# Attention on one core: output bias added by GpSimd, three PSUM banks for the maxima and one for the value sums, the transposition of the maxima one product later

## The chip, the cores and the metric

The kernel runs on one core of one Trainium2 chip. Its time is the device time of one execution in microseconds (us); a comparison uses the median of several executions. TensorE (PE) does the matrix products, VectorE (DVE), ScalarE (ACT) and GpSimd (POOL) do the elementwise work, SyncE (SP) issues most DMAs. The engines run their own instruction streams in program order and wait for each other by semaphores. PE writes its products into PSUM, which has eight banks of 512 fp32 columns; DVE and ACT read them from there.

## The reference, cut to what matters

Two transformer layers on x of 8 batches of 512 tokens of 128 features. The change lies in the attention of the first layer:

```python
q = (x @ Wq.T + bq).reshape(b, n, H, HD)      # xn; H = 16 heads of HD = 8
k = (x @ Wk.T + bk).reshape(b, n, H, HD)
v = (x @ Wv.T + bv).reshape(b, n, H, HD)
score = jnp.einsum('bihd,bjhd->bhij', q, k)
attn = jax.nn.softmax(score / SQRT_D, axis=-1)
o = jnp.einsum('bhij,bjhd->bihd', attn, v).reshape(b, n, f)
return o @ Wo.T + bo                           # then x = x + this + ffn
...
```

## The kernel before

The kernel runs four stages: a preparation (normalisation, Q, K, V, router), the attention of layer 0, its experts, and layer 1. The attention stage runs from about 119 to 637 us of the span.

The attention goes through 8 batches. A batch has 16 heads in 4 groups of 4 heads, and 512 keys in 4 key tiles of 128. One **unit** u (0 to 15) is one key tile of one group (group u//4, tile u%4). Per unit:

- PE makes 4 **score products** (one head each, 128 keys x 512 queries, bf16, L826), ACT takes their exponentials (L671), and PE applies the values to them: 4 fp32 products on 32 columns of the array each, side by side (L838, 8 records). This step is called AV(u) below. The scores run one unit ahead of AV.
- The softmax needs each query's maximum first. PE makes 4 **max products** (128 queries x 512 keys of one head, L806) for a group two groups ahead, and DVE reduces each to one column of `mx` (L728). A group has 16 of them, spread over 4 units.
- At the first unit of a group (u = 0, 4, 8, 12) PE transposes the 16 finished columns (L813), ACT negates them (`neg_max`, L677), POOL splits them into three bf16 parts (`split`), and SP writes these as three extra rows of Q for the scores of the next group.

PE's order within unit u is: max product 0, score 0 of unit u+1, max 1, score 1, max 2, score 2, AV(u), max 3, score 3. The wait of a product for the reduction (or exponential) that last read its bank stands in front of it. The scores use three banks in turn, the max products two (`SM + hp`), the value sums two (`AVB + g // 2`, one per half of the batch, 8 units each), and one bank, MISC, holds all small things.

Around this go the ends of a batch: `evacuate` (ACT copies a finished half of the value sums out of PSUM, after the exponentials of units 0 and 8), transpositions of the halves (`transpose_out`, at u = 2 for the second half of the batch before and u = 10 for the first half), DVE's `invert` and `normalise` (u = 3 and 11), `transpose_normalised` (u = 5), the output projection of the batch before (`project`, u = 6; per 128 tokens a one-row product of ones with the bias `bo` and a product with `wo`), and `result` (DVE adds it to x at u = 7). Batches 1 to 6 run in a loop over pairs, where waits are computed in registers; batches 0 and 7 are written out. At units 8 to 15 of batch 7 there are no max products left. All orders are written out by hand; each engine's program is one function.

Of the kernel before, what the change touches and what calls it, by code (L numbers as in the profile page):

```python
# [10 lines left out]
P = 128  # L11
TT = T // P
# [57 lines left out]
def build(nc, a, out):  # L70
# [33 lines left out]
    with ctx:  # L104
# [402 lines left out]
        def attention(v_all, xf_tok, QZ, KS, VA, s_qk, scale):  # L507
# [8 lines left out]
            with stage() as (st, sem):  # L516
# [12 lines left out]
                wo, bo, one = t("wo", [P, F]), t("bo", [1, F]), t("one", [1, P])  # L529
# [9 lines left out]
                s_w, s_one = s("wo_loaded"), s("ones_set")  # L539
# [13 lines left out]
                SM, AVB, MISC = 3, 5, 7  # L553
# [7 lines left out]
                def misc(name, b, edge):  # L561

                    if edge == 0:
                        return 1 + FIRST_ORDER.index(name)
                    if edge == B:
                        return 6 + 8 * (B - 1) - 1 + ["TB", "OT", "WO"].index(name)
                    return (b - 1) * 8 + 6 + FULL_ORDER.index(name)

# [15 lines left out]
                with nc.Block() as block:  # L584
                    @block.sync
                    def _(sp):
                        sp.dma_start(wo[:, :], a["WoT"]).then_inc(s_w, 16)
                        sp.dma_start(bo[:, :], a["bo"]).then_inc(s_w, 16)
# [29 lines left out]
                    def _(pool):  # L618
# [17 lines left out]

                        nc.gpsimd.memset(w[:, :, :], 0.0).then_inc(s_wfr, 1)
                        values(0, 0, False)
# [8 lines left out]
                        for b in range(B):  # L647
                            for g in range(G):
                                if b < B - 1 or g < G - 1:
                                    split(b * 4 + (g + 1), (g + 1) % 2, b * 2 + (g + 1) // 2, b == 0 and g == 0)  # L650
                                if g == 0 and b < B - 1:
                                    values(b + 1, 1 - b % 2, b != 0)
                                for _ in range(3):
                                    if done < 2 * NT:
                                        scatter(done)
                                        done += 1
# [7 lines left out]
                    def _(act):  # L664
# [16 lines left out]
                        def evacuate(b, half, edge):  # L681
                            act.wait_ge(s_av, b * 16 + 8 * (half + 1))
                            if edge != 0:
                                if half == 0:
                                    act.wait_ge(s_full, (misc("TA", b - 1, prev(edge)) if edge != 1 else misc("TA", 0, 0)) + 1)
                                else:
                                    act.wait_ge(s_full, misc("TA", b, edge) + 1)
                            nc.scalar.copy(OA[:, half, :], ps[:, AVB + half, :]).then_inc(s_oa, 1)
# [9 lines left out]
                        def step(b, p, turn, edge):  # L698
                            for u in range(16):
                                exps(b, p, edge, u, range(3))  # L700
                                if u % 4 == 0 and not (edge == B - 1 and u == 12):
                                    g = u // 4
                                    neg_max(b * 4 + (g + 1), (g + 1) % 2, misc(f"m{u}", b, edge),
                                            not (edge == 0 and g == 0))
                                if u == 6 and edge != 0:
                                    out_T(b - 1, misc("OT", b, edge))
                                exps(b, p, edge, u, range(3, J))
                                if u == 0 and edge != 0:
                                    evacuate(b - 1, 1, prev(edge))
                                if u == 8:  # L710
                                    evacuate(b, 0, edge)
# [8 lines left out]
                    def _(dve):  # L720
                        def maxima(b, edge, g, u, which):

                            x = b * 4 + (g + 2)
                            for i in which:
# [3 lines left out]
                                nc.vector.reduce_max(mx[:, g % 2, col:col + 1], ps[:, SM + i % 2, :], AX.X).then_inc(s_mxr, 1)  # L728
# [19 lines left out]
                        def result(b, use):  # L748
                            dve.wait_ge(s_full, use + 1)
                            nc.vector.tensor_tensor(x_tok[:, span(b, TT), :], ps[:, MISC, :].rearrange("p (i f) -> p i f", f=F),  # L750
                                                    x_tok[:, span(b, TT), :], ALU.add).then_inc(s_free, 1)

                        nc.vector.memset(one[:, :], 1.0).then_inc(s_one, 1)
                        dve.wait_ge(s_w, 32)
# [36 lines left out]
                    def _(pe):  # L791
# [3 lines left out]
                        def max_products(b, p, turn, edge, g, u, which):  # L795
# [4 lines left out]
                            for i in which:  # L800
                                hp, pl, qt = i % 2, u // 2, 2 * (u % 2) + i // 2
                                k = 16 * (g + 2) + 4 * u + i
                                if not (edge == 0 and k < 2):
                                    pe.wait_ge(s_mxr, b * 64 + (k - 1))
                                q, kk = heads(p ^ over, hp, 2 * g2 + pl, 2 * KROWS)
                                nc.tensor.matmul(ps[:, SM + hp, :], q[:, qt * P:(qt + 1) * P], kk, start=True, stop=True  # L806
# [22 lines left out]
                        def apply_values(b, p, edge, u):  # L829
# [3 lines left out]
                            if u % 8 == 0 and edge != 0:  # L833
                                pe.wait_ge(s_oa, (b - 1) * 2 + (u // 8 + 1))
                            pe.wait_ge(s_pr, b * 64 + 4 * (u + 1))
                            at = 9 if g % 2 == 0 else 0
                            for j in range(J):
                                last = nc.tensor.matmul(ps[32 * j:32 * j + 32, AVB + g // 2, :],  # L838
# [28 lines left out]
                        pe.wait_ge(s_one, 1)  # L867
# [7 lines left out]
                        def step(b, p, turn, edge):  # L875
                            for u in range(16):
# [3 lines left out]
                                for n in range(4):  # L880
# [8 lines left out]
                                    if n == 0 and u % 4 == 0 and not (edge == B - 1 and u == 12):  # L889
# [860 lines left out]
```

## Time and profile before

| | us |
|---|---|
| median of 3 executions (lowest, highest) | 1229.43 (1227.75, 1230.8) |
| the profiled execution: its time, its span | 1233.06, 1231.3 |
| PE, DVE, ACT, POOL busy | 1012.6, 863.2, 719.6, 648.6 |
| L728, 512 reductions of the maxima: busy, idle before for PE | 327.6, 144.8 |
| L671, 512 exponentials: busy, idle before for PE | 283.7, 110.7 |
| L862, 64 one-row bias products: busy | 17.3 |

Times are those of one profiled execution on the chip. Busy time counts an engine's own instructions; "idle before" is the time in which the engine waited ahead of such an instruction, and the arrow names what ended the wait. A matmul's record covers its latency, so consecutive records overlap and starts tell more than durations.

### The profile page before, as it was taken

How to read it: one execution, taken by the hardware profiler on the slowest of the kernel's cores; microseconds unless marked ns; L12 is line 12 of the kernel's file. 1: busy time of each engine (PE TensorE's matmuls, PEld its weight loads, DVE VectorE, ACT ScalarE, POOL GpSimd, SP SyncE). 2: the span in 40 equal slices, each digit the busy share in tenths (PEclk: the TensorE clock that was granted, in tenths of full speed). 3: DMA queues.
4: the chain of work that ended last, by engine and by line, in shares of the span. 5: the costliest groups of instructions: out<-in, count | busy, mean ns of one | idle time of the engine just before them, and what ended most of it. 6: DMA issues, size and time to landing. Idle time of an engine off the chain costs nothing. (4 is left out here: it accounts for less than half of the span.)

```text
span 1231.3 us, 17409 instructions
## 1 busy us (share of the span) xinstructions
PE 1012.6 (82%) x4837; PEld 544.7 (44%) x4837; DVE 863.2 (70%) x1403; ACT 719.6 (58%) x1277; POOL 648.6 (53%) x608
## 2 busy tenths in 40 slices
PE   0663899999999999999958999999816899999994
PEld 0442122323232323232227666776604676677773
DVE  5456877676767676767518777776616999999993
ACT  2554266666656565656637667777505666666652
POOL 7632233232323231111215777777544999999995
PEclk9876699999989998999879999999957999999996
DMA  9262031212121212020023444444042011110000
GB/s 286 64 141 54 27 65 32 49 34 47 34 46 31 48 33 35 17 36 2 1 64 114 130 128 129 130 130 130 30 62 35 7 20 26 26 18 9 5 10 13
DMA packets 78035, 70.78 MB, mean 57 GB/s; under 512 B 14314, under 2 KB 68718, under 8 KB 77102
## 3 DMA queue, kind: packets, MB, share of 16 engines
q1 hardware_dynamic: 62510, 54.91, 17.4%
q0 software_dynamic: 13440, 14.56, 5.4%
q10 hardware_dynamic: 2016, 0.50, 0.2%
q8 instruction: 30, 0.49, 0.2%
q14 instruction: 39, 0.32, 0.1%
HBM read 50.79 MB, written 24.96 MB: 62 GB/s over the span
## 5 line engine op out<-in xcount | busy, mean ns | idle before, releaser
L728 DVE TENSOR_REDUCE mx_a<-ps 128x1 f32<-128x512 f32 x512 | 327.6, 684 | 147.9 <-PE ps L806 144.8
L671 ACT ACTIVATE PR_a<-ps 128x512 f32<-128x512 f32 x512 | 283.7, 599 | 119.1 <-PE ps L826 110.7
L806 PE MATMUL ps<-KS,QZ 96*128 96x512 bf16 x512 | 208.6, 408 | 24.5 <-DMA bo_a<-in_bo 11.0
L826 PE MATMUL ps<-QZ,KS 99*128 99x512 bf16 x512 | 198.1, 392 | 21.2 <-ACT PR_a L671 20.5
L156 POOL TENSOR_TENSOR mrow_a<-nm_a,unit_col 16x128 bf16<-16x128 f32 x32 | 12.4, 389 | 341.0 <-ACT nm_a L677 341.0
L1318 POOL TENSOR_TENSOR pv<-ex,qkv 128x2048 f32<-128x2048 f32 x32 | 150.6, 4708 | 11.8 <-ACT ex L1557 11.7
L806 PEld LDWEIGHTS ps<-KS,QZ 96*128 96x128 bf16 x512 | 50.3, 98 | 236.8 <-DVE mx_a L728 194.0
L838 PE MATMUL ps<-PR_a,VA 128*32 128x512 f32 x1024 | 139.1, 616 | 0.7 <-ACT PR_a L671 0.7
L971 POOL TENSOR_TENSOR w_lo_e<-raw_e,w_hi_e 128x512 fp32r<-128x512 f32 x69 | 89.2, 1307 | 67.8 <-ACT w_hi_e L999 67.4
L1639 PE MATMUL ps<-prod,ident 128*128 128x256 f32 x512 | 114.2, 381 | 8.1 <-issue 7.5
L977 POOL DMA_INDIRECT ytok<-yt_e,dest_e x92 | 94.2, 1024 | 31.5 <-issue 24.0
L1639 PEld LDWEIGHTS ps<-prod,ident 128*128 128x128 f32 x512 | 96.0, 190 | 24.1 <-issue 11.5
L1115 PE MATMUL ps<-x_hi_e,w_hi_e 128*128 128x512 f32 x184 | 79.5, 432 | 18.7 <-DVE h_e L1065 18.7
L1437 DVE TENSOR_REDUCE o<-pv 128x128 f32<-128x2048 f32 x32 | 72.3, 2258 | 12.7 <-POOL pv L1318 12.7
L1065 DVE SCALAR_TENSOR_TENSOR h_e<-ps,bias_e,act_a_e 128x512 f32<-128x512 f32 x92 | 68.6, 746 | 15.0 <-ACT act_a_e L1017 14.4
L826 PEld LDWEIGHTS ps<-QZ,KS 99*128 99x128 bf16 x512 | 50.7, 100 | 63.6 <-ACT PR_a L671 39.9
L1038 ACT CAST h_hi_e<-h_e 128x512 fp32r<-128x512 f32 x92 | 57.0, 620 | 36.5 <-DVE h_e L1065 36.5
L1102 DVE TENSOR_TENSOR h_lo_e<-h_e,h_hi_e 128x512 fp32r<-128x512 f32 x92 | 74.2, 807 | 0.1
L1117 PE MATMUL ps<-x_hi_e,w_lo_e 128*128 128x512 f32 x184 | 73.2, 398 | 0.0
L1116 PE MATMUL ps<-x_lo_e,w_hi_e 128*128 128x512 f32 x184 | 72.9, 396 | 0.0
L643 POOL DMA_INDIRECT xs<-xf_tok,place x64 | 62.7, 979 | 16.4 <-issue 16.4
L161 DVE TENSOR_TENSOR prod<-ps,qkv 128x1792 f32<-128x1792 f32 x32 | 63.2, 2014 | 5.4 <-ACT qkv L1536 5.4
(238 smaller groups left out, 1807.2 us busy)
## 6 DMA issues: line engine op xcount, KB each, us to landing
QZ<-qscr SPq DMA_DIRECT2D x96, 64.0 KB
xs<-in_blank SPq DMA_DIRECT2D x1, 6072.0 KB, 23.9
xt_e<-xs SPq DMA_DIRECT2D x23, 264.0 KB, 3.9
raw_e<-in_W1a SPq DMA_DIRECT2D x23, 256.0 KB, 2.9
raw_e<-in_W1b SPq DMA_DIRECT2D x23, 256.0 KB, 3.3
raw_e<-in_W SPq DMA_DIRECT2D x23, 256.0 KB, 3.6
x_tok<-ytok POOLq DMA_DIRECT2D x16, 256.0 KB, 5.0
qscr<-part_p SPq DMA_DIRECT2D x16, 192.0 KB, 2.8
```

Source lines behind the costliest of these rows:

```text
L671: nc.scalar.activation(PR[:, u % 2, j, :], ps[:, pos % 3, :], ACT.Exp, scale=scale).then_inc(s_pr, 1)
L728: nc.vector.reduce_max(mx[:, g % 2, col:col + 1], ps[:, SM + i % 2, :], AX.X).then_inc(s_mxr, 1)
L806: nc.tensor.matmul(ps[:, SM + hp, :], q[:, qt * P:(qt + 1) * P], kk, start=True, stop=True).then_inc(s_mxp, 1)
L826: nc.tensor.matmul(ps[:, pos % 3, :], k[:, kt * P:(kt + 1) * P], q, start=True, stop=True).then_inc(s_sc, 1)
L838: last = nc.tensor.matmul(ps[32 * j:32 * j + 32, AVB + g // 2, :], VA[:, p, kt * H + 4 * j + g, at:at + 32], PR[:, u % 2, j, :], start=(g ...
L971: nc.gpsimd.tensor_tensor(w_lo[s % NB][:, n, :], raw[s % 2][:, n, :], w_hi[s % NB][:, n, :].bitcast(FP32), ALU.subtract).then_inc(s_wlo, 1)
L977: nc.gpsimd.indirect_dma_start(out=ytok[:, :], out_offset=bass.IndirectOffsetOnAxis(ap=dest[:, s % 4, i:i + 1], axis=0), in_=yt[:, s % 2, ...
L1102: nc.vector.tensor_tensor(h_lo[:, ft, :], h32[:, ft % 2, :], h_hi[:, ft, :].bitcast(FP32), ALU.subtract).then_inc(s_lo, 1)
L1115: nc.tensor.matmul(out, hi, m_hi, start=start, stop=False)
L1117: return nc.tensor.matmul(out, lo, m_hi, start=False, stop=stop)
L1318: nc.gpsimd.tensor_tensor(pv[:, k, :].rearrange("p (h d g) -> p h d g", d=D, g=H), ex[:, j % 2, k, :].rearrange("p (h g) -> p h g", g=H).u ...
L1639: last = nc.tensor.matmul(ps[:, SC, k * HH:(k + 1) * HH], ident[:, :], prod[:, j % 2, k, d * HH:(d + 1) * HH], start=d == 0, stop=d == D - 1)
```

## The change

The bias `bo` is loaded as a tile of 128 equal rows, and POOL adds it to the rows of x of each batch, at group 1 of that batch, ahead of three scatters; the one-row products and their `ones` tile go, and `result` waits for POOL. The banks are dealt anew: the max products use three banks in turn, the value sums one. A max product now waits for the reduction three before it; as 64 products per batch don't divide by three, the first product of each 64 (it comes at u = 8) waits for the one just before it. `evacuate` moves ahead of the third exponential of units 0 and 8, and AV(0) and AV(8) wait for the evacuation of the half before. The transposition of the maxima follows score 1 of its unit, not score 0.

```diff
-                s_w, s_one = s("wo_loaded"), s("ones_set")
+                s_w, s_xb = s("wo_loaded"), s("bias_added")
-                SM, AVB, MISC = 3, 5, 7
+                SM, AVB, MISC = 3, 6, 7
+                def max_bank(g, u, i):
+                    return SM + (16 * ((g + 2) % 4) + 4 * u + i) % 3
...
-                        sp.dma_start(bo[:, :], a["bo"]).then_inc(s_w, 16)
+                        sp.dma_start(bo[:, :], a["bo"].to_broadcast([P, F])).then_inc(s_w, 16)
...
+                        def add_bias(b):
+                            rows = x_tok[:, span(b, TT), :]
+                            nc.gpsimd.tensor_tensor(rows, rows, bo[:, :].unsqueeze(1).to_broadcast([P, TT, F]), ALU.add).then_inc(s_xb, 1)
...
                         nc.gpsimd.memset(w[:, :, :], 0.0).then_inc(s_wfr, 1)
+                        pool.wait_ge(s_w, 32)
...
+                                if g == 1:
+                                    add_bias(b)
...
-                            nc.scalar.copy(OA[:, half, :], ps[:, AVB + half, :]).then_inc(s_oa, 1)
+                            nc.scalar.copy(OA[:, half, :], ps[:, AVB, :]).then_inc(s_oa, 1)
...
-                                exps(b, p, edge, u, range(3))
+                                exps(b, p, edge, u, range(2))
+                                if u == 0 and edge != 0:
+                                    evacuate(b - 1, 1, prev(edge))
+                                if u == 8:
+                                    evacuate(b, 0, edge)
+                                exps(b, p, edge, u, range(2, 3))
...
                             dve.wait_ge(s_full, use + 1)
+                            dve.wait_ge(s_xb, b + 1)
...
-                                if not (edge == 0 and k < 2):
-                                    pe.wait_ge(s_mxr, b * 64 + (k - 1))
+                                if not (edge == 0 and k < 3):
+                                    pe.wait_ge(s_mxr, b * 64 + k - {0: 0, 1: 3, 2: 3}.get(k % 64, 2))
...
-                            if u % 8 == 0 and edge != 0:
-                                pe.wait_ge(s_oa, (b - 1) * 2 + (u // 8 + 1))
+                            if u % 8 == 0 and not (edge == 0 and u == 0):
+                                pe.wait_ge(s_oa, b * 2 + u // 8)
...
-                                nc.tensor.matmul(ps[:, MISC, at], one[:, :], bo[:, :], start=True, stop=False)
-                                last = nc.tensor.matmul(ps[:, MISC, at], oT[:, at], wo[:, :], start=False, stop=True)
+                                last = nc.tensor.matmul(ps[:, MISC, at], oT[:, at], wo[:, :], start=True, stop=True)
...
-                                    if n == 0 and u % 4 == 0 and not (edge == B - 1 and u == 12):
+                                    if n == 1 and u % 4 == 0 and not (edge == B - 1 and u == 12):
                                         transpose_max(b * 4 + g, g, misc(f"m{u}", b, edge))
```

PE at unit 8 of a batch in the loop, right after AV(7), before the change (L806 are max products, L826 scores, L813 the transposition of the maxima; the waits are for semaphores of the names in brackets):

```order
L806 MATMUL ps<-KS,QZ 128x512 [waits max_taken_a]
L826 MATMUL ps<-QZ,KS 128x512 [waits probs_ready_a]
L799 ISA
L804 REGISTER_ALU [waits qk_loaded0]
L806 MATMUL ps<-KS,QZ 128x512 [waits max_taken_a]
L826 MATMUL ps<-QZ,KS 128x512 [waits probs_ready_a]
L810 ISA
L812 REGISTER_ALU [waits max_taken_a]
L813 MATMUL ps<-ident,mx_a 16x128 [waits misc_bank_free_a]
```

The same place after the change, where L816 are the max products, L836 the scores and L823 the transposition:

```order
L816 MATMUL ps<-KS,QZ 128x512 [waits max_taken_a]
L836 MATMUL ps<-QZ,KS 128x512 [waits probs_ready_a]
L809 ISA
L814 REGISTER_ALU [waits qk_loaded0]
L816 MATMUL ps<-KS,QZ 128x512 [waits max_taken_a]
L836 MATMUL ps<-QZ,KS 128x512 [waits probs_ready_a]
L814 REGISTER_ALU
L816 MATMUL ps<-KS,QZ 128x512 [waits max_taken_a]
L836 MATMUL ps<-QZ,KS 128x512 [waits probs_ready_a]
L820 ISA
L822 REGISTER_ALU [waits max_taken_a]
L823 MATMUL ps<-ident,mx_a 16x128 [waits misc_bank_free_a]
```

One more max product and one more score stand ahead of the transposition, so seven products follow AV(7) down to and with it, where there were five.

ACT at unit 0 of a batch in the loop, from the second exponential (L671) on, before the change (L677 is `neg_max`, L688 the evacuation):

```order
L671 ACTIVATE PR_a<-ps 128x512 [waits scores_ready_a]
L670 REGISTER_ALU
L671 ACTIVATE PR_a<-ps 128x512 [waits scores_ready_a]
L674 ISA
L676 REGISTER_ALU [waits misc_bank_full_a]
L677 ACTIVATE nm_a<-ps 16x128 [waits max_parts_ready_a]
L678 REGISTER_ALU
L670 REGISTER_ALU [waits neg_max_ready_a,values_applied_a]
L671 ACTIVATE PR_a<-ps 128x512 [waits scores_ready_a]
L682 ISA
L687 ISA [waits values_applied_a]
L688 COPY OA_a<-ps 128x512 [waits misc_bank_full_a]
```

And after the change, where L681 are the exponentials, L687 `neg_max` and L698 the evacuation:

```order
L681 ACTIVATE PR_a<-ps 128x512 [waits scores_ready_a]
L692 ISA
L697 ISA [waits values_applied_a]
L698 COPY OA_a<-ps 128x512 [waits misc_bank_full_a]
L680 REGISTER_ALU [waits values_applied_a]
L681 ACTIVATE PR_a<-ps 128x512 [waits scores_ready_a]
L684 ISA
L686 REGISTER_ALU [waits misc_bank_full_a]
L687 ACTIVATE nm_a<-ps 16x128 [waits max_parts_ready_a]
L688 REGISTER_ALU
L680 REGISTER_ALU [waits neg_max_ready_a,values_applied_a]
L681 ACTIVATE PR_a<-ps 128x512 [waits scores_ready_a]
```

The evacuation, with its wait for the value sums, has moved from behind the fourth exponential to between the second and the third, ahead of `neg_max`.

## Rows read from the trace of the kernel before

**Rows 1.** Busy time by stretch: PE, PEld, DVE, ACT, POOL, granted clock, DMA share, GB/s.

```profile
360.00:420.00 60.00, 55.17 (x288) 16.63 (x288) 41.95 (x70) 37.62 (x72) 18.88 (x29) 1.00 0.17 41
```

**Rows 2.** Timeline, batch 2, AV(9) to AV(10): start, us, engine, line, operation.

```profile
301.10 1.06 PE L838 MATMUL ps<-PR_a,VA 128*32 128x512 f32 x8
...
302.10 0.39 PE L806 MATMUL ps<-KS,QZ 96*128 96x512 bf16 x1
...
302.53 2.48 DVE L728 TENSOR_REDUCE mx_a<-ps 128x1 f32<-128x512 f32 x4 [0.82 <-PE ps L806]
...
302.75 2.37 ACT L671 ACTIVATE PR_a<-ps 128x512 f32<-128x512 f32 x4 [0.94 <-PE ps L826]
302.77 0.38 PE L826 MATMUL ps<-QZ,KS 99*128 99x512 bf16 x1
303.27 0.10 PEld L806 LDWEIGHTS ps<-KS,QZ 96*128 96x128 bf16 x1 [0.63 <-DVE mx_a L728]
...
304.41 1.07 PE L838 MATMUL ps<-PR_a,VA 128*32 128x512 f32 x8
```

**Rows 3.** Timeline, batch 2, AV(11) to AV(12), with the transposed maxima between.

```profile
308.00 1.06 PE L838 MATMUL ps<-PR_a,VA 128*32 128x512 f32 x8
...
310.25 0.27 PE L813 MATMUL ps<-ident,mx_a 128*16 128x128 f32 x1 [0.20 <-DVE mx_a L728]
...
311.01 1.57 ACT L671 ACTIVATE PR_a<-ps 128x512 f32<-128x512 f32 x3 [0.19 <-PE ps L826]
...
311.66 0.39 PE L826 MATMUL ps<-QZ,KS 99*128 99x512 bf16 x1 [0.48 <-ACT PR_a L671]
...
311.98 0.63 PE L838 MATMUL ps<-PR_a,VA 128*32 128x512 f32 x3
```

**Rows 4.** Timeline of PE, batch 1, AV(6) to AV(8), with the projection.

```profile
225.71 1.07 PE L838 MATMUL ps<-PR_a,VA 128*32 128x512 f32 x8
...
227.24 0.48 PE L862 MATMUL ps<-bo_a,one_a 1*128 1x128 f32 x2
...
230.47 0.38 PE L806 MATMUL ps<-KS,QZ 96*128 96x512 bf16 x1
...
232.18 1.06 PE L838 MATMUL ps<-PR_a,VA 128*32 128x512 f32 x8
...
236.17 1.06 PE L838 MATMUL ps<-PR_a,VA 128*32 128x512 f32 x8
```

**Rows 5.** Timeline, ACT and POOL, around AV(0) of batch 2.

```profile
264.14 0.58 ACT L688 COPY OA_a<-ps 128x512 f32<-128x512 f32 x1
...
265.35 1.03 POOL L156 TENSOR_TENSOR VA<-v_all,unit_col 128x512 f32<-128x512 f32 x1
```

**Rows 6.** Timeline of POOL, batch 2, the split of group 1's maxima.

```profile
277.81 0.39 POOL L156 TENSOR_TENSOR mrow_a<-nm_a,unit_col 16x128 bf16<-16x128 f32 x1 [7.73 <-ACT nm_a L677]
```

**Rows 7.** Timeline, start of the stage.

```profile
121.05 1.04 PE L806 MATMUL ps<-KS,QZ 96*128 96x512 bf16 x2 [11.05 <-DMA bo_a<-in_bo]
121.77 11.04 DVE L728 TENSOR_REDUCE mx_a<-ps 128x1 f32<-128x512 f32 x16 [2.34 <-PE ps L806]
```

**Rows 8.** Timeline of PE, the last projection, behind batch 7.

```profile
629.94 0.79 PE L862 MATMUL ps<-bo_a,one_a 1*128 1x128 f32 x2
```

**Rows 9.** Timeline of PE, AV(6) and AV(8) of batches 2 and 7.

```profile
286.03 1.07 PE L838 MATMUL ps<-PR_a,VA 128*32 128x512 f32 x8
...
297.80 0.64 PE L838 MATMUL ps<-PR_a,VA 128*32 128x512 f32 x4
...
593.71 1.07 PE L838 MATMUL ps<-PR_a,VA 128*32 128x512 f32 x8
...
606.73 0.64 PE L838 MATMUL ps<-PR_a,VA 128*32 128x512 f32 x4
```

**Rows 10.** Busy time by stretch, columns as in group 1, behind batch 1's projection.

```profile
292.00:293.00 1.00, 1.00 (x4) 0.26 (x3) 0.84 (x2) 0.64 (x2) 0.00 (x0) 0.50 0.00 0
```

More of the change, by code:

```diff
@@ L528, in attention @@
                 mrow = t("mrow", [16, 2, 3, P], BF16)
-                wo, bo, one = t("wo", [P, F]), t("bo", [1, F]), t("one", [1, P])
+                wo, bo = t("wo", [P, F]), t("bo", [P, F])
                 NW = 9 * F // BLK
@@ L707, in step @@
                                 exps(b, p, edge, u, range(3, J))
[L708 to L711, printed above, removed]
                         pipelined(act, B, 2, 1, 1, step)
@@ L727, in maxima @@
                                 dve.wait_ge(s_mxp, n + 1)
-                                nc.vector.reduce_max(mx[:, g % 2, col:col + 1], ps[:, SM + i % 2, :], AX.X).then_inc(s_mxr, 1)
+                                nc.vector.reduce_max(mx[:, g % 2, col:col + 1], ps[:, max_bank(g, u, i), :], AX.X).then_inc(s_mxr, 1)
                         def rows():
@@ L749, in result @@
                             dve.wait_ge(s_full, use + 1)
+                            dve.wait_ge(s_xb, b + 1)
                             nc.vector.tensor_tensor(x_tok[:, span(b, TT), :], ps[:, MISC, :].rearrange("p (i f) -> p i f", f=F),
                                                     x_tok[:, span(b, TT), :], ALU.add).then_inc(s_free, 1)
-                        nc.vector.memset(one[:, :], 1.0).then_inc(s_one, 1)
-                        dve.wait_ge(s_w, 32)
                         for g in (-2, -1):
@@ L802, in max_products @@
                                 k = 16 * (g + 2) + 4 * u + i
-                                if not (edge == 0 and k < 2):
-                                    pe.wait_ge(s_mxr, b * 64 + (k - 1))
+                                if not (edge == 0 and k < 3):
+                                    pe.wait_ge(s_mxr, b * 64 + k - {0: 0, 1: 3, 2: 3}.get(k % 64, 2))
                                 q, kk = heads(p ^ over, hp, 2 * g2 + pl, 2 * KROWS)
-                                nc.tensor.matmul(ps[:, SM + hp, :], q[:, qt * P:(qt + 1) * P], kk, start=True, stop=True
+                                nc.tensor.matmul(ps[:, max_bank(g, u, i), :], q[:, qt * P:(qt + 1) * P], kk, start=True, stop=True
                                                  ).then_inc(s_mxp, 1)
@@ L837, in apply_values @@
                             for j in range(J):
-                                last = nc.tensor.matmul(ps[32 * j:32 * j + 32, AVB + g // 2, :],
+                                last = nc.tensor.matmul(ps[32 * j:32 * j + 32, AVB, :],
                                                         VA[:, p, kt * H + 4 * j + g, at:at + 32], PR[:, u % 2, j, :],
@@ L861, in project @@
                                 at = slice(i * P, (i + 1) * P)
-                                nc.tensor.matmul(ps[:, MISC, at], one[:, :], bo[:, :], start=True, stop=False)
-                                last = nc.tensor.matmul(ps[:, MISC, at], oT[:, at], wo[:, :], start=False, stop=True)
+                                last = nc.tensor.matmul(ps[:, MISC, at], oT[:, at], wo[:, :], start=True, stop=True)
                             last.then_inc(s_full, 1)
                         pe.wait_ge(s_w, 32)
-                        pe.wait_ge(s_one, 1)
                         for u in range(4):
```

## The prediction

> **What bounds the kernel now.** I read the busy time by stretch first. In a minute of the attention stage without disturbance [rows 1] PE is busy 55.2 of 60 us, DVE 42.0 and ACT 37.6, at a granted clock of 1.00. So PE looks nearly full, but its records overlap, and the timeline says more. I list the starts of AV(u) over the whole stage and go through the stretches between them, which I call intervals.
>
> A plain interval takes 3.31 us (301.10 to 304.41) [rows 2]. PE starts max 3 of the unit 1.00 after AV (302.10), and three products later it is at 302.77, so a product that waits for nothing costs 0.223. DVE starts its reduction 0.43 after the product (302.53) and had been idle for 0.82: while AV ran, PE gave it nothing, since with two banks it could be only two products ahead. Then it turns round: PE waits 0.63 for DVE at 303.27, which is 0.74 after that reduction started, and again before max 2. DVE's four reductions take 2.48 and ACT's four exponentials 2.37, both below 3.31. Neither engine is full: PE and DVE starve each other in turn, because two banks don't bridge AV.
>
> At the first unit of a group the interval is 3.98 [rows 3], and another loop sets it: AV, max 3, its reduction, the transposition (2.25 after AV), ACT's negation, exponential 3 of the unit, score 2 of the next (0.65 after that exponential started), AV (0.32 after the score). From the transposition to AV it is 1.73. More banks don't shorten this loop.
>
> **The change part by part.** I walk along PE with the gaps above, AV at 0.
>
> *Three banks, plain intervals.* Now a product waits for the reduction three before it. If PE waits for nothing, max 3 starts at 1.00, the other seven of its eight products follow at 0.223, and the next AV 0.32 after the last: 1.00 + 1.56 + 0.32 = 2.88. DVE needs 2.48 and ACT 2.37 within that, so both follow. PE itself becomes the bound. The tightest wait: max 2, at 1.00 + 6 x 0.223 = 2.34, needs the reduction of max 3, which starts at 1.43 and releases at 1.43 + 0.74 = 2.17. Gain 0.43 each. There are 55 such intervals (10 in batch 0, 7 in each of batches 1 to 6, 3 in batch 7): **-23.7**. In 14 intervals with transposed value sums (behind u = 2 and u = 10) part of today's wait is covered by those transpositions; the gain lies between 0 and 0.43, I take 0.25, nearer to the plain one: **-3.5**.
>
> *Projection.* From AV(6) to the first one-row product are 1.53, the eight products take 3.23, 0.404 each, and the interval 6.47 [rows 4]. Four remain: 1.53 + 1.62 to max 0, five products of 0.223, 0.32: 4.58. Gain 1.89, in 7 batches: **-13.2**. The eighth projection stands alone at the end of the stage, each pair of records 0.79 long [rows 8]; nothing covers it, so its four one-row products are worth 1.6 to 3.2, and I take 3.0, nearer to the row of that place: **-3.0**.
>
> *Transposition one product later, first of 64, evacuation.* The transposition is now the seventh product behind AV: 1.00 + 6 x 0.223 = 2.34 instead of 2.25; +0.09 in 15 intervals (into u = 4 and u = 12). Into u = 0 the evacuation stands ahead of exponential 2: it waits for AV's end (1.06), takes 0.58 [rows 5], so the exponential starts at 1.64 and releases score 1 at 2.29; the transposition follows at 2.51, +0.26 in 7 intervals and once in batch 7 at u = 8. Into u = 8 of the other batches max 0 is the first of 64 and waits for the reduction just ahead: 1.00 + 0.43 + 0.74 = 2.17, and the transposition four products behind it starts at 3.06: +0.81, 7 times. In all **+9.2**. The new wait of AV(0) and AV(8) for the evacuation costs nothing more, as AV waits for exponential 3, which ACT now takes behind it.
>
> *Unchanged.* Between AV(5) and AV(6) ACT's copy `out_T` still stands between two exponentials, and score 0 of the next batch still waits for the last exponential of this one; neither chain holds a max bank.
>
> *Start.* The first 32 reductions run at 0.69 (11.04 for 16) [rows 7], against 0.62 in rows 2; if three banks let them, **-2.2**. The stage's first product waits for `bo`, which now is 128 rows instead of one. Cost between 0 and 2.3 (DVE's wait from its readiness to the first product, in which a whole load and a product lie; at worst one more such load). I take **+0.5**, near the lower end, since `wo`, as large as the new `bo`, already lands within that same wait. The Trainium skill ("VectorE: DVE Perf Modes", section on the TRN2 errata) puts a VectorE instruction from PSUM at 120 cycles plus the elements; its estimate for 512 at 0.96 GHz is 0.66, by which this item would be -1.0 instead of -2.2. The trace's own 0.62 is a little lower, and it decides.
>
> *POOL.* `add_bias` is a sum of 128x512; a POOL product of that size takes 1.03 [rows 5], twice that if two full operands count. POOL waits 7.73 for the next maxima [rows 6], so it is hidden; uncovered, the eight would cost 8. `result` comes 18 units after its `add_bias` and won't wait.
>
> Sum: -23.7 - 3.5 - 13.2 - 3.0 + 9.2 - 2.2 + 0.5 = **-35.9**.
>
> *Clock.* In four of the seven projections within the batches the granted clock falls to 0.50 (1.2 GHz) near their end, while PE is fully busy with these fp32 products [rows 10]. From AV(6) to AV(8) an undisturbed batch takes 10.46 [rows 4], the first with the drop 11.77, the last 13.02 [rows 9], the two others as the last: 1.3 + 3 x 2.56 = 9.0. The drops come when the eight products, 3.23 long, are nearly done; the new projection is half as long. I take them as gone: **-9.0**, and keep 0 as the other end.
>
> Together -44.9. Off the profiled execution's own 1233.06 this is 1188; it lies 3.6 above the median of 1229.43, and off that it is 1184.5. The result is a median, so I forecast **1185**.
>
> **The rivals.**
> (1) The clock drops stay, in these projections or elsewhere. For it: they follow the fp32 products, of which half remain. Against: the three undisturbed projections ran all eight without one. Time 1194.
> (2) The lookahead yields half. PE's loop has a register step ahead of most products; rows 2 show it keeping 0.223 over four products, never over eight. If other small waits bring a plain interval to 3.1, 12 are lost: 1197, and 1206 with the drops. Faster batches also leave the loads of the next batch's Q and K less time before unit 8: some 3 us of it (three plain gains and the projection's) go per batch.
> (3) Slower: PE's clock falls within the batches. Place: the wait of 1.2 us that PE still has behind each transposition (1.73 less score 2's 0.32 and one product), now beside three cycling banks. At 1.2 GHz a PE-bound interval would be twice 2.88, so each costs 2.88 more, and the gain is gone from 16 of the 128 intervals on; with a quarter of them the time would be 1277. Against it: rows 1 hold such waits, and 0.63 in every plain interval, at a clock of 1.00. The Trainium skill speaks for it ("TensorE: Matmul & The Clock Gate", section on psum-queue depth-cycling): kernels that cycle through PSUM banks idle in small pieces and their clock swings. By that rule, the trace so far disagrees, as two cycling banks ran at 1.00.
> (4) The change does little because the group loop of rows 3 rules everywhere. Then plain intervals would already take 3.98, which they don't; I give it nothing.
>
> **How the numbers follow.** The forecast gets 0.50, and for itself 1176 to 1192 (the open ends above: the transposed sums 3.5 either way, `bo` 2, the drops partly). Rival 1 gets 0.20, rival 2 0.24, rival 3 0.06. The range from 1174 to 1207 leaves out most of rival 3 and the tails. This kernel's measurement can tell a change of about 0.3% from none, 3.7 us. All but rival 3 end far on the faster side: faster 0.93, same 0.02, slower 0.05.
>
> **What would show it.** Plain intervals of 2.9 with no wait of PE for DVE, and DVE idle before each max 3; a PE busy share near full. Intervals into u = 4, 8, 12, 0 of about 4.1, 4.8, 4.1, 4.2. Four fp32 products in the projection and an interval of 4.6, without a fall of the clock. One last projection shorter by 3. The forecast is wrong if PE's gaps between waiting-free products grow over a run of eight, if max products still wait in plain intervals, or if the clock falls in new places.

## The result and the profile after

| kernel | median us | lowest to highest |
|---|---|---|
| before | 1230.12 | 1227.75 to 1233.26 (4 runs) |
| after | 1182.86 | 1181.91 to 1185.84 (4 runs) |

The ratio is 0.962, with an interval from 0.9596 to 0.9644: the change is faster by 47 us. The profiled execution took 1183.37 us over a span of 1181.6. Its page says of the engines and of the costliest groups:

```profile
PE 962.7 (81%) x4773; PEld 540.6 (46%) x4773; DVE 860.0 (73%) x1402; ACT 707.1 (60%) x1277; POOL 660.8 (56%) x616
...
L739 DVE TENSOR_REDUCE mx_a<-ps 128x1 f32<-128x512 f32 x512 | 323.6, 682 | 111.2 <-PE ps L816 111.1
L681 ACT ACTIVATE PR_a<-ps 128x512 f32<-128x512 f32 x512 | 269.8, 602 | 94.6 <-PE ps L836 86.8
```

What DVE and ACT still wait for is PE. The busy time by stretch (PE, PEld, DVE, ACT, POOL, granted clock, DMA share, GB/s) of the same 60 us as [rows 1] looks hardly different:

```profile
360.00:420.00 60.00, 53.98 (x309) 17.58 (x307) 46.20 (x77) 39.73 (x78) 20.37 (x30) 1.00 0.19 42
```

PE's busy time is 54.0 where it was 55.2, at the same clock, but 309 records of products stand in these 60 us where 288 stood. The busy share of an engine whose records overlap tells little; the intervals tell. This is the timeline of the plain interval of [rows 2], AV(9) to AV(10) of batch 2 (start, us, engine, line, operation, idle time before):

```profile
289.89 1.06 PE L848 MATMUL ps<-PR_a,VA 128*32 128x512 f32 x8
...
290.89 0.39 PE L816 MATMUL ps<-KS,QZ 96*128 96x512 bf16 x1
...
291.32 2.48 DVE L739 TENSOR_REDUCE mx_a<-ps 128x1 f32<-128x512 f32 x4 [0.36 <-PE ps L816]
291.54 2.06 ACT L681 ACTIVATE PR_a<-ps 128x512 f32<-128x512 f32 x4 [0.78 <-PE ps L836]
...
292.43 0.38 PE L836 MATMUL ps<-QZ,KS 99*128 99x512 bf16 x1
...
292.74 1.06 PE L848 MATMUL ps<-PR_a,VA 128*32 128x512 f32 x8
```

From 290.89 to 292.43 PE starts eight products without a wait, 1.54 for seven gaps, 0.22 each, and the next AV 0.31 later: 2.85 in all. PE's wait of 0.63 for a reduction is gone, and DVE has 0.36 to spare where it had 0.82.

The projection of batch 1, AV(6) to AV(7), beside [rows 4]:

```profile
221.65 1.07 PE L848 MATMUL ps<-PR_a,VA 128*32 128x512 f32 x8
...
223.09 1.05 PE L872 MATMUL ps<-wo_a,oT_a 128*128 128x128 f32 x8
...
223.98 0.38 PE L816 MATMUL ps<-KS,QZ 96*128 96x512 bf16 x1
...
225.38 0.16 PEld L848 LDWEIGHTS ps<-PR_a,VA 128*32 128x32 f32 x8 [0.43 <-ACT PR_a L681]
```

The four products (each recorded in two passes, so x8) take 0.89, from 223.09 to 223.98: 0.22 each. The interval is 3.73 where it was 6.47.

Into u = 8 of batch 2, AV(7) to AV(8), the kernel has lost time:

```profile
282.25 1.06 PE L848 MATMUL ps<-PR_a,VA 128*32 128x512 f32 x8
...
283.39 0.58 ACT L698 COPY OA_a<-ps 128x512 f32<-128x512 f32 x1 [0.81 <-PE ps L848]
...
284.43 0.39 PE L816 MATMUL ps<-KS,QZ 96*128 96x512 bf16 x1 [0.57 <-DVE mx_a L739]
...
285.31 0.27 PE L823 MATMUL ps<-ident,mx_a 128*16 128x128 f32 x1
...
286.73 0.39 PE L836 MATMUL ps<-QZ,KS 99*128 99x512 bf16 x1 [0.93 <-ACT PR_a L681]
...
287.05 1.06 PE L848 MATMUL ps<-PR_a,VA 128*32 128x512 f32 x8
```

The first of 64 starts 2.18 behind AV, the transposition 3.06 behind it, and the interval is 4.80 (3.99 before). Into u = 0 it is 4.40 (4.07), into u = 4 4.14 (4.07), into u = 12 4.05 (3.98).

The granted clock is 1.00 in all projections within the batches now, but it falls in two other places, behind PE's wait of 1.22 into u = 8 of batch 1 and at the same place of batch 5, where the wait is 1.00. First the timeline of PE in batch 1, then the busy time by stretch:

```profile
230.15 0.45 PE L836 MATMUL ps<-QZ,KS 99*128 99x512 bf16 x1 [1.22 <-ACT PR_a L681]
...
230.53 1.94 PE L848 MATMUL ps<-PR_a,VA 128*32 128x512 f32 x8
```

```profile
231.00:232.00 1.00, 1.00 (x8) 0.00 (x0) 0.00 (x0) 0.56 (x2) 0.89 (x1) 0.50 0.00 0
```

AV itself takes 1.94 instead of 1.06 at the lower level (1.2 GHz), and the interval behind u = 8 takes 4.36 (4.43 in batch 5) where others have 2.85. The interval into u = 8 of batch 1 is 5.15 where the odd batches 3 and 5 have 4.88 and 4.87; as the clock fell at 230.3, these 0.3 lie ahead of the fall, in a longer wait of PE for ACT. At the start of the stage the clock is at 0.50 until 151.8, and the first two intervals take 5.40 and 3.06.

The start, which answers to [rows 7]:

```profile
118.04 0.42 SPq L591 DMA_DIRECT2D bo_a<-in_bo  x1
...
120.96 3.19 PE L816 MATMUL ps<-KS,QZ 96*128 96x512 bf16 x6 [12.52 <-DMA bo_a<-in_bo]
...
132.16 8.46 DVE L739 TENSOR_REDUCE mx_a<-ps 128x1 f32<-128x512 f32 x14 [0.90 <-PE ps L816]
```

From the issue of `bo` to PE's first product 2.92 pass (1.44 before); the reductions run at 0.60 (8.46 for 14).

**Where the 49.7 us between the two spans lie.** AV(0) of batch 0 to AV(15) of batch 7 went from 475.39 to 433.91: -41.5. AV(15) to the last copy of the stage's end went from 13.24 to 8.96: -4.3. From the issue of the load of `wo` to AV(0): -0.7. The stage itself began 1.6 earlier, and what lies behind it is 1.7 shorter; neither is touched by the change, and their size changes between profiles. The 41.5 come out of the intervals: 55 x -0.46 (plain) = -25.3, 14 x -0.31 = -4.3, 7 x -2.74 (projection) = -19.2, +9.8 for the boundaries into u = 0, 4, 8 and 12, +0.5 for one wait for the load of K in batch 0, +0.3 for the longer wait for ACT in batch 1, -9.0 for the clock in the projections, +3.1 for it behind u = 8, +2.8 for it at the start: -41.3, within 0.2 of the whole.

### The profile page after: what moved, and what is told of

It is laid out like the page before. It is cut to its first block and busy times, and to the rows that moved or that the text cites. A ratio compares the mean times of both kernels' runs of the same rounds, so it can differ in the third digit from the quotient of the medians.

```text
span 1181.6 us, 17326 instructions
## 1 busy us (share of the span) xinstructions
PE 962.7 (81%) x4773; PEld 540.6 (46%) x4773; DVE 860.0 (73%) x1402; ACT 707.1 (60%) x1277; POOL 660.8 (56%) x616
## 5 line engine op out<-in xcount | busy, mean ns | idle before, releaser
L739 DVE TENSOR_REDUCE mx_a<-ps 128x1 f32<-128x512 f32 x512 | 323.6, 682 | 111.2 <-PE ps L816 111.1
L681 ACT ACTIVATE PR_a<-ps 128x512 f32<-128x512 f32 x512 | 269.8, 602 | 94.6 <-PE ps L836 86.8
L836 PE MATMUL ps<-QZ,KS 99*128 99x512 bf16 x512 | 195.8, 388 | 39.2 <-ACT PR_a L681 38.6
L816 PE MATMUL ps<-KS,QZ 96*128 96x512 bf16 x512 | 204.4, 402 | 17.0 <-DMA bo_a<-in_bo 12.5
L816 PEld LDWEIGHTS ps<-KS,QZ 96*128 96x128 bf16 x512 | 50.5, 99 | 180.0 <-DVE mx_a L739 105.7
L836 PEld LDWEIGHTS ps<-QZ,KS 99*128 99x128 bf16 x512 | 50.1, 99 | 102.9 <-ACT PR_a L681 64.5
```

What stands on the lines that cost most here:

```text
L681: nc.scalar.activation(PR[:, u % 2, j, :], ps[:, pos % 3, :], ACT.Exp, scale=scale).then_inc(s_pr, 1)
L739: nc.vector.reduce_max(mx[:, g % 2, col:col + 1], ps[:, max_bank(g, u, i), :], AX.X).then_inc(s_mxr, 1)
L816: nc.tensor.matmul(ps[:, max_bank(g, u, i), :], q[:, qt * P:(qt + 1) * P], kk, start=True, stop=True).then_inc(s_mxp, 1)
L836: nc.tensor.matmul(ps[:, pos % 3, :], k[:, kt * P:(kt + 1) * P], q, start=True, stop=True).then_inc(s_sc, 1)
```

## Experiments

My theory was the sum of the prediction as the traces had corrected it: three banks give the plain intervals, the bias products cost far more than a product's 0.22, and the transposition one product later is a loss. The table has the intervals by kernel, in us; each ratio is to the kernel before, run beside it. Into u = 8 the value is that of the even batches 2 to 6; in several kernels the odd ones take 0.07 to 0.09 more, and batches 0, 1 and 7 stand apart.

| kernel | median | ratio, interval | plain | into u = 4 | into u = 8 | into u = 0 | projection |
|---|---|---|---|---|---|---|---|
| before | | | 3.31 | 4.07 | 3.99 | 4.07 | 6.47 |
| after | 1182.86 | 0.962, 0.9596 to 0.9644 | 2.85 | 4.14 | 4.80 | 4.40 | 3.73 |
| two banks | 1215.33 | 0.9889, 0.9861 to 0.9916 | 3.31 | 4.44 | 4.36 | 4.44 | 4.04 |
| bias only | 1201.99 | 0.9776, 0.9749 to 0.9802 | 3.31 | 4.06 | 3.98 | 4.07 | 4.04 |
| bias, 128 rows | 1208.70 | 0.9827, 0.9806 to 0.9848 | 3.31 | 4.07 | 3.98 | 4.06 | 4.93 |
| bias, one wide row | 1213.59 | 0.9861, 0.9832 to 0.9889 | 3.31 | 4.07 | 3.99 | 4.07 | 5.28 |
| transposed early | 1170.99 | 0.952, 0.9502 to 0.9537 | 2.85 | 4.07 | 4.36 | 4.06 | 3.74 |
| evacuation behind | 1176.44 | 0.9585, 0.9566 to 0.9604 | 2.85 | 4.14 | 4.79 | 4.14 | 3.74 |
| free bank at the wrap | 1181.63 | 0.9617, 0.9601 to 0.9633 | 2.85 | 4.14 | 4.36 | 4.41 | 3.74 |
| bias load off the start | 1181.52 | 0.9599, 0.9574 to 0.9624 | 2.85 | 4.13 | 4.80 | 4.42 | 3.74 |
| all four | 1165.57 | 0.9473, 0.9456 to 0.949 | 2.85 | 4.07 | 3.98 | 4.07 | 3.74 |

**Two banks** (the changed kernel, its max products in two banks again).

```diff
-                    return SM + (16 * ((g + 2) % 4) + 4 * u + i) % 3
+                    return SM + i % 2
...
-                                    pe.wait_ge(s_mxr, b * 64 + k - {0: 0, 1: 3, 2: 3}.get(k % 64, 2))
+                                    pe.wait_ge(s_mxr, b * 64 + (k - 1))
```

> The changed kernel with the max products in two banks again (one bank stays empty), all else as changed. Theory: the third bank is what lets PE run through a plain interval, so plain intervals go back from 2.85 to 3.31 and the 14 with transposed value sums from 3.28 to about 3.59, +29 us; into u = 8 the wait of the first of 64 products goes, 8 times about 0.7, -6. Time about 1206. Rival: the gain came from the other parts (evacuation moved, one bank for the value sums, the transposition later); then plain intervals stay at 2.85 and the time is near 1183.

The plain interval is back at 3.31 and the time 32 us above the changed kernel's: the third bank is what gives the plain intervals. It is 9 us more than expected, as the boundaries into u = 4, 8 and 12 came out some 0.3 longer: with two banks the later transposition costs 0.37 into u = 4, with three 0.07.

**Bias only** (the kernel before, with the bias added by POOL and no one-row products; banks and order as before).

```diff
-                                nc.tensor.matmul(ps[:, MISC, at], one[:, :], bo[:, :], start=True, stop=False)
-                                last = nc.tensor.matmul(ps[:, MISC, at], oT[:, at], wo[:, :], start=False, stop=True)
+                                last = nc.tensor.matmul(ps[:, MISC, at], oT[:, at], wo[:, :], start=True, stop=True)
...
+                                if g == 1:
+                                    add_bias(b)
```

> The kernel before with the bias part alone: GpSimd adds it, no one-row products, banks and orders as before. Theory: without the alternation of one-row and full products the four left take 0.22 each and not 0.40, so the interval with the projection falls from 6.47 to about 4.0, 7 times 2.4 = 17, the last projection saves 4.3, the longer load of the bias costs 1.5: about 1210, and down to 1201 if the four clock drops inside the projections go. Rival (the forecast's price of 0.40 for each product left): 7 times 1.6 and 3 at the end, 1217, or 1208 without the drops; the interval is then 4.85.

The projection interval falls by 2.43 to 4.04, and no clock falls are left within the batches. That is 7 x 2.43 + 9.0 = 26.0 of the 28 us; a price of 0.40 for each product that stays, which would have given 4.85, is refuted.

**Bias, 128 rows** (the kernel before, with 128 equal bias rows times a tile of 1/128, so that all eight products have one shape).

```diff
-                wo, bo, one = t("wo", [P, F]), t("bo", [1, F]), t("one", [1, P])
+                wo, bo, one = t("wo", [P, F]), t("bo", [P, F]), t("one", [P, P])
...
-                        sp.dma_start(bo[:, :], a["bo"]).then_inc(s_w, 16)
+                        sp.dma_start(bo[:, :], a["bo"].to_broadcast([P, F])).then_inc(s_w, 16)
...
-                        nc.vector.memset(one[:, :], 1.0).then_inc(s_one, 1)
+                        nc.vector.memset(one[:, :], 1.0 / P).then_inc(s_one, 1)
```

> The kernel before, whose bias products have 128 rows (1/128 times 128 equal rows of the bias) in place of one; their number stays eight. Theory (the change between one row and 128 rows is what costs, not the product): eight products take about 8 x 0.22 = 1.8 us and not 3.2, the interval about 5.0, 7 times 1.45 and 3 at the end less 1.5 for the load: about 1218, less if clock drops go. Rival (a fp32 product with weights of its own costs 0.40 whatever its rows): interval 6.47, time 1231.

Timeline of PE in its projection of batch 1:

```profile
227.38 0.39 PE L862 MATMUL ps<-bo_a,one_a 128*128 128x128 f32 x2
227.60 0.39 PE L863 MATMUL ps<-wo_a,oT_a 128*128 128x128 f32 x2
227.83 0.39 PE L862 MATMUL ps<-bo_a,one_a 128*128 128x128 f32 x2
...
229.17 0.38 PE L806 MATMUL ps<-KS,QZ 96*128 96x512 bf16 x1
```

Eight products of 128 rows start 0.22 apart, 1.79 together where the mixed eight took 3.23, and the clock does not fall. So neither the number of products nor their columns made them slow.

Each product has a load of its weights (PEld), and the records of these loads show where the alternation costs. In the kernel before, the load starts only with its product, here the first one of 128 rows in batch 1:

```profile
227.65 0.30 PEld L863 LDWEIGHTS ps<-wo_a,oT_a 128*128 128x128 f32 x2
227.66 0.49 PE L863 MATMUL ps<-wo_a,oT_a 128*128 128x128 f32 x2
```

With 128 rows throughout it starts 0.11 ahead of its product:

```profile
227.49 0.30 PEld L863 LDWEIGHTS ps<-wo_a,oT_a 128*128 128x128 f32 x2
227.60 0.39 PE L863 MATMUL ps<-wo_a,oT_a 128*128 128x128 f32 x2
```

So it is in all eight projections of either kernel: at each change between one row and 128 rows the load starts no earlier than 0.03 ahead of its product. Eight such changes make 1.44 (3.23 less 1.79), an estimate of 0.18 each.

**Bias, one wide row** (the kernel before, with one one-row product of 512 columns ahead of the four products of 128 rows: the same rows and columns, with one change of shape in place of seven).

```diff
-                                nc.tensor.matmul(ps[:, MISC, at], one[:, :], bo[:, :], start=True, stop=False)
-                                last = nc.tensor.matmul(ps[:, MISC, at], oT[:, at], wo[:, :], start=False, stop=True)
+                            nc.tensor.matmul(ps[:, MISC, :], one[:, :], bo[:, :, :].rearrange("p i f -> p (i f)"), start=True, stop=False)
...
+                                last = nc.tensor.matmul(ps[:, MISC, at], oT[:, at], wo[:, :], start=False, stop=(i == TT - 1))
```

> The kernel before, with one one-row bias product of 512 columns ahead of the four 128-row products instead of one of 128 columns ahead of each: the same columns of the same shapes, but one change of shape per projection instead of eight (a bias row four times as long is loaded for it). Theory, that it is the change between one-row and 128-row products that cost: 512 columns at 0.22 us per 128 are 0.88, four 128-row products 0.9, so a projection interval of 4.9 to 5.1 us as with 128-row bias products, no clock drops in the projections, and 1230 - 7 x 1.5 - 9 - 1.5 = 1209 us. Rival, that the one-row product itself is slow whatever stands beside it (0.81 per pair less 0.22, so 0.59 per 128 columns): 4 x 0.59 + 0.9 = 3.25, the projection interval stays at 6.4, the clock falls in it as before, and the time stays at 1230 us.

```profile
224.17 1.12 PE L860 MATMUL ps<-bo_a,one_a 1*128 1x512 f32 x2
...
225.22 1.16 PE L863 MATMUL ps<-wo_a,oT_a 128*128 128x128 f32 x8
...
226.22 0.38 PE L806 MATMUL ps<-KS,QZ 96*128 96x512 bf16 x1
```

On this timeline the one-row product takes 1.05 (0.26 per 128 columns) and the four others 0.25 each down to the next max product: 2.05 for what cost 3.23 in turn. The clock does not fall within the batches. The interval of 5.28 lies nearer to the theory's 4.9 to 5.1 than to the rival's 6.4, but above it, and so does the time. Two changes of shape are left, into the one-row product and out of it, and at both the weight load starts with its product; at 0.18 each they make the 0.35 by which 5.28 exceeds the 4.93 of the run with 128 rows. So of the bias products' price of 2.43, 1.54 (6.47 less 4.93) goes with the alternation and 0.89 (4.93 less 4.04) with the products being there at all. All four falls of the clock are gone in each of the three runs; as the projections are shorter in all three, they don't part the alternation from the length.

**Transposed early** (the changed kernel, with the transposition behind score 0 again).

```diff
-                                    if n == 1 and u % 4 == 0 and not (edge == B - 1 and u == 12):
+                                    if n == 0 and u % 4 == 0 and not (edge == B - 1 and u == 12):
```

> The changed kernel with the transposition of the maxima back in its old place, behind score 0. Theory: it was delayed by the later place only, since PE idles over 1 us behind it anyway: into u = 4 and 12 0.08 less each (15 times), into u = 8 0.44 less (7 times), into u = 0 about 0.3 less: -6 us, about 1177. Rival: at the old place PE waits for the reduction and the two products behind it come late for what follows; then intervals into u = 4, 8, 12 grow and the time is 1183 or more.

It is 12 us faster than the changed kernel, twice what was expected. In the two profiles the intervals at the boundaries give 6.8 of it. The other part, 5.5, is the clock: there is no fall within the batches, and at the start it reaches full level 0.8 behind AV(0) instead of 5.9.

**Evacuation behind** (the changed kernel, with the evacuation behind the third exponential).

```diff
-                                exps(b, p, edge, u, range(2))
+                                exps(b, p, edge, u, range(3))
                                 if u == 0 and edge != 0:
                                     evacuate(b - 1, 1, prev(edge))
                                 if u == 8:
                                     evacuate(b, 0, edge)
-                                exps(b, p, edge, u, range(2, 3))
```

> The changed kernel with the evacuation of the value sums one exponential later, behind the third one of units 0 and 8 (still ahead of the negated maxima). Theory: ahead of the third exponential it holds score 1 and so the transposition into u = 0; behind it, it lies in ACT's wait for the transposition. Intervals into u = 0 go from 4.40 to about 4.15, 7 times, into u = 8 nothing as the first of 64 products rules there: -2 us, about 1181. Rival: the evacuation now delays the negated maxima and the fourth exponential, so that AV(0) comes later: 1183 or more.

Into u = 0 0.26 are won, exactly the term of the prediction; into u = 8 nothing in the even batches, since the wrap sets that interval (in the odd ones 0.08, in batch 1 0.36, where the longer wait for ACT is gone, and in batch 7 0.33, where there is no first of 64). The median is 6.4 below the changed kernel's where 2 were expected, but the intervals of the ratios overlap, and in this profile the stage began 4.8 earlier, which the edit does not touch. The clock falls around u = 8 of batch 0, from 168.9 to 179.2, where PE had waited 1.57 for the load of K and 0.91 for ACT; it does not fall in batches 1 to 7.

**Free bank at the wrap** (the changed kernel; the last of the 64 max products takes the bank that leaves the first of the next 64 a free one).

```diff
-                    return SM + (16 * ((g + 2) % 4) + 4 * u + i) % 3
+                    r = 16 * ((g + 2) % 4) + 4 * u + i
+                    return SM + (1 if r == 63 else r % 3)
...
-                                    pe.wait_ge(s_mxr, b * 64 + k - {0: 0, 1: 3, 2: 3}.get(k % 64, 2))
+                                    pe.wait_ge(s_mxr, b * 64 + k - {0: 3, 1: 1, 2: 3, 63: 1}.get(k % 64, 2))
```

> The changed kernel with another dealing of the three banks where the count of 64 ends: product 63 of a batch takes the bank of product 61, so the first of the next 64 waits for no fresh reduction and the second only for the one two before. Theory: into u = 8 the transposition starts at about 2.61 behind AV and not at 3.06; intervals of 4.80 and 4.88 become about 4.36 and 4.44, 7 times -0.44 = -3, and the clock drops of the changed kernel, which follow PE's longest waits there, go too, up to -3.5: 1176 to 1180. Rival: the loads of the next batch's Q and K end the wait at u = 8, not the bank; then those intervals stay.

Into u = 8 of batches 2 to 6 the interval falls from 4.80 to 4.36 or 4.44 as the theory has it. In batch 1 it is 4.94: there the load of K holds the second max product for 0.43, which is the rival's wait. The falls of the clock in batches 1 and 5 are gone, but not because the wait ahead of them is: PE's wait for ACT in batch 1 is the same 1.22, and AV behind it takes 1.07.

```profile
230.06 0.39 PE L837 MATMUL ps<-QZ,KS 99*128 99x512 bf16 x1 [1.22 <-ACT PR_a L682]
...
230.38 1.07 PE L849 MATMUL ps<-PR_a,VA 128*32 128x512 f32 x8
```

A new fall stands behind u = 8 of batch 0, where PE waits 0.80 for the load of K and 0.91 for ACT; in the changed kernel it waits 1.07 and 0.91 there and the clock stays. The median is not apart from the changed kernel's.

**Bias load off the start** (the changed kernel; PE and POOL wait for `wo` and `bo` only where they use them).

```diff
-                        pe.wait_ge(s_w, 32)
                         for u in range(4):
                             max_products(0, 0, lambda o=0: 0, 0, -2, u, range(4))
...
                             max_products(0, 0, lambda o=0: 0, 0, -1, u, range(4))
+                        pe.wait_ge(s_w, 32)
```

> The changed kernel in which TensorE waits for the loads of Wo and of the bias only ahead of the first scores, and GpSimd only ahead of its first sum with the bias, not at the start of the stage. Theory: the load of the bias as 128 rows holds the first max product for about 3 us in the changed kernel (issued at 118.04, product at 120.96), so 3 us go: about 1180. Rival: the loads of Q and K of batch 0 hold the first product anyway; then nothing changes.

```profile
118.58 0.38 SPq L590 DMA_DIRECT2D wo_a<-in_WoT  x1
118.62 5.56 PE L817 MATMUL ps<-KS,QZ 96*128 96x512 bf16 x10 [9.21 <-PEq L119]
```

On this timeline PE starts with the stage, 0.04 behind the issue of the first load, and AV(0) follows that issue by 25.0 instead of 28.3. The 3.3 us are not to be told apart in the medians; the clock falls again at u = 8 of batches 1 and 5, at the same places as in the changed kernel.

**All four** (the changed kernel with the four edits above together).

```diff
-                                    if n == 1 and u % 4 == 0 and not (edge == B - 1 and u == 12):
+                                    if n == 0 and u % 4 == 0 and not (edge == B - 1 and u == 12):
...
+                    return SM + (1 if r == 63 else r % 3)
```

> The changed kernel with all four: transposition in its old place, evacuation behind the third exponential, the other dealing of banks at the end of 64, and the waits for Wo and the bias later. Theory: intervals into u = 4, 8, 12 and 0 all at 3.98 to 4.07, which is 1 + 6 + 1 + 2 us less than the changed kernel in all, 3 us less at the start, no clock drops (3.5): about 1167. Rival: what the single changes gain is the same wait counted twice; then it stays near the 1171 of the early transposition alone.

The timeline into u = 8 of batch 2:

```profile
272.05 1.07 PE L849 MATMUL ps<-PR_a,VA 128*32 128x512 f32 x8
...
274.29 0.27 PE L824 MATMUL ps<-ident,mx_a 128*16 128x128 f32 x1 [0.20 <-DVE mx_a L740]
...
275.71 0.39 PE L837 MATMUL ps<-QZ,KS 99*128 99x512 bf16 x1 [0.48 <-ACT PR_a L683]
...
276.03 1.07 PE L849 MATMUL ps<-PR_a,VA 128*32 128x512 f32 x8
```

The transposition is 2.24 behind AV, as in [rows 3], and the interval 3.98. All boundaries are back at their length before the change but one (into u = 8 of batch 0, 4.55 where it was 3.90, as PE waits 0.78 for the load of K), the plain intervals and the projection keep what was won, and the clock does not fall within the batches. It is 17 us faster than the changed kernel, near the theory's 1167 and apart from the rival's 1171.

## Why the prediction was right, and which steps missed

The forecast of 1185 against 1182.86 is right in time and in its main cause, the plain intervals, but some terms missed in opposite directions, and that it comes within 2 us is in part luck.

- **Three banks, plain intervals.** Right: 2.85 where 2.88 was worked out, no wait of PE for DVE in them, and two banks bring 3.31 back. Rival 2, the lookahead yielding half, is out. Only its last remark was seen in the changed kernel, once: the load of K for the next batch held PE for 1.07 at u = 8 of batch 0 and made that interval 0.5 longer.
- **Intervals with transposed value sums.** Mis-sized a little: 0.31, not 0.25.
- **Projection.** Mis-sized, the largest miss. The step took 0.404, the mean over eight products that alternate in shape, as the price of each of the four that stay. They take 0.22, so the gain is 2.74 and not 1.89, 19.2 us and not 13.2. The bias-only run shows it alone, and the runs with 128 rows and with one wide row show that the mean belonged to the mixture, in which each weight load starts only with its product.
- **Last projection.** Same miss: the end of the stage shortened by 4.3, not 3.0. The rows of that place stood at a clock of 0.50 (eight products, 5.62 in all); the four left take 1.33, at 1.00 for the first 0.5.
- **Transposition, first of 64, evacuation.** Right in mechanism and near in size: +9.8 against +9.2 (its terms add up to 9.1). Into u = 8 it is 4.80, as forecast; into u = 0 the loss is 0.33 and not 0.26, and the interval 4.40, where the forecast's signs say 4.2 though its own term gives 4.33 (0.26 of the evacuation, as the run that moves it back shows, and 0.07 of the later transposition). That the later transposition is a loss is shown by the run that takes it back.
- **Start.** The reductions came to 0.60 each and gave more than was forecast: from PE's first product to the first scores 3.2 are won, not 2.2. The load of `bo` was mis-sized: +1.5 and not +0.5. From the first scores to AV(0) 1.1 are lost, with the later transposition and the clock still at 0.50, and no term stood for that. That `wo` landed within the old wait did not make 128 rows of `bo` free.
- **POOL.** Right: `add_bias` takes 1.26, eight times, and nothing waits for it.
- **Clock.** Half right. Gone from the projections, as forecast, but the forecast kept no price for new places: 3.1 behind u = 8 and 2.8 at the start, which took back 5.9 of the 9.0. The two falls at u = 8 stand at rival 3's place, behind waits of 1.22 and 1.00, in 2 intervals and not in the 16 that it needed to turn the sign; that the waits cause them is not shown. The argument against that rival, that rows 1 hold such waits, was weak: in the kernel before PE waits 0.48 there [rows 3], and it is the later transposition, with fewer products behind it, that makes it 0.93 to 1.22. So part of rival 1, falls elsewhere, came true. Plain intervals ran at 1.00 both with two banks in turn [rows 1] and a wait of 0.63 in each [rows 2] and with three banks and no wait, in the 60 us shown above. The Trainium skill ("TensorE: Matmul & The Clock Gate", section on psum-queue depth-cycling) tells of a kernel that cycles through PSUM banks, idles in small pieces between its products and has its clock swing; for the plain intervals the traces disagree.

The miss of the projection (-6.0), of its last one (-1.3), of the plain intervals (-1.6) and of the transposed ones (-0.8) on one side, and of the clock (+5.9), the start (+1.0), the boundaries (+0.6), the wait for K (+0.5) and the longer one for ACT (+0.3) on the other, nearly cancel: -9.7 and +8.3. The rest of the 49.7 us is the 3.3 that the two profiles differ by ahead of the stage and behind it.

What stays open: how the clock's start hangs on the change. In the five profiles with the late transposition (after, two banks, evacuation behind, wrap, bias load) the clock reaches 1.00 from 3.9 to 5.9 behind AV(0), in the six with the early one from 1.0 ahead of it to 3.5 behind it; one profile each, and no run changed the transposition at the start alone. Nor do the runs tell what the falls at u = 8 hang on. The length of the wait just ahead does not decide: 1.22 and 1.00 had a fall in the changed kernel (batches 1 and 5) and in the run with the later bias load, but 1.01 in batch 3 had none in either, nor had 1.22 with the free bank at the wrap, nor 1.17 with two banks.

## What to carry to other kernels

Price what stays of a mixed sequence of products from a row in which it stands alone, not from the mean over the mixture, and look at whether the weight loads start ahead of their products. A third bank lets PE run ahead over a long instruction, where a turn-taking wait in the timeline asks for it, but a count that the banks don't divide leaves one product per round with no lookahead, and the bank dealt to the last product can mend that. When several edits come together, take the ones that forecast a loss back one by one: here the early transposition, the evacuation, the wrap and the load are worth 17 us together, of which the early transposition alone gave 12; the other three taken one by one are not clearly apart from the changed kernel in time.

## What the runs showed of the hardware

- A one-row fp32 product of 128 columns in turn with one of 128 rows cost 0.404 each; eight of 128 rows cost 0.22 each; one one-row product of 512 columns cost 1.05, and the four behind it 0.25 each. In turn, each weight load started with its product (227.65 and 227.66); among equal rows it started 0.11 ahead (227.49 and 227.60). The four falls of the clock in the batches of the kernel before were in none of the three profiles in which the shapes no longer alternated, one of which has the same number of products and columns.
- In the changed kernel the clock fell where PE came out of waits of 1.22 and 1.00, with the intervals around at 1.00; AV took 1.94 in place of 1.06 then. A wait of 1.01 at the same place of batch 3 had no fall.
- A load of 128 equal rows of `bo` reached PE 2.92 after its issue, one of a single row 1.44.
- DVE's maximum of 128x512 from PSUM repeats every 0.60 when it waits for nothing (8.46 for 14); POOL's sum of x's rows and the repeated bias, 128x512 in fp32, takes 1.26.
